# A deformable convolution with attention and experts: every second slot's copy out of PSUM on ScalarE

### What is the reference?

```python
x = x + conv(group_norm(x))            # deformable convolution: 8 groups of 32 channels, 9 points each,
                                       # bilinear samples: v[y0, x0] * (wy0 * wx0) + ... (four corners)
t = to_tokens(x)
t = t + attention(layer_norm(t))       # 8 heads: softmax over the places, eidetic = x_proj^T w, out = eidetic w
t = t + experts(layer_norm(t))         # 8 experts, the best 2 of each token, hidden width 512
```

```python
samp = gather(y0, x0) * (wy0 * wx0) + gather(y0, x0 + 1) * (wy0 * wx1) + ...
out = einsum('bhwgkc,bhwgk->bhwgc', samp, weights)
```

### What was edited?

A slot is lifted if its number within its image is odd and it belongs to image 0, or if that number is odd and under 46. For those slots ScalarE makes the copy (`lift`), behind its ramps of the same slot, and counts it on a semaphore of its own; VectorE leaves them out. TensorE's waits for copied slots become waits for both counts.

```diff
+def lifted(n):
+    slot = n % SLOTS
+    return slot % 2 == 1 and (n < SLOTS or slot < 46)
+
+LIFTED = [0]
+for _n in range(LAST):
+    LIFTED.append(LIFTED[-1] + lifted(_n))
...
+        def wait_taken(eng, slots):
+            eng.wait_ge(s.a_taken, slots - LIFTED[slots])
+            if LIFTED[slots]:
+                eng.wait_ge(s.a_lifted, LIFTED[slots])
...
             def contract(ig):
-                pe.wait_ge(s.a_taken, GROUP_SLOTS * (ig + 1))
+                wait_taken(pe, GROUP_SLOTS * (ig + 1))
...
                 elif at == 9:
-                    pe.wait_ge(s.a_taken, n - 1)
+                    wait_taken(pe, n - 1)
                 else:
-                    pe.wait_ge(s.a_taken, n - 2)
+                    wait_taken(pe, n - 2)
...
+            def lift(n):
+                bank = PRODUCT_BANK[n % GROUP_SLOTS]
+                first, m = first_column(n)
+                act.wait_ge(s.a_summed, n + 1)
+                act.activation(asb[:, :, :, first:first + m].rearrange("p x i m -> p i x m"),
+                               ps[:, bank:bank + 2, 0:GRID * m].rearrange("p i (m x) -> p i x m", x=GRID),
+                               ACT.Copy).then_inc(s.a_lifted, 1)
...
                         x_ramp(ch + 2, 1)
                         x_ramp(ch + 2, 2)
+                if lifted(n):
+                    lift(n)
                 if n % GROUP_SLOTS == 0 and n:
                     spread_out(n // GROUP_SLOTS - 1)
...
-                take(n)
+                if not lifted(n):
+                    take(n)
```

More of the change, by code:

```diff
@@ L104 @@
 rows_even rows_odd values_even values_odd
-x_away x_within x_ready y_away y_within y_ready a_summed a_taken out_summed out_copied
+x_away x_within x_ready y_away y_within y_ready a_summed a_taken a_lifted out_summed out_copied
 projected conv_added
```

### Where does the old version spend its time?

One profiled execution on the slowest core, in us unless ns is written; L12 is line 12 of the kernel. 1 busy time (PEld: TensorE's weight loads), 2 busy tenths in 40 slices (PEclk: granted clock), 3 DMA queues, 4 the chain that ended last, 5 costly groups with the idle time before them and its releaser, 6 DMA issues.

```text
span 1462.3 us, 50670 instructions
## 1 busy us (share of the span) xinstructions
PE 1083.4 (74%) x22444; PEld 852.9 (58%) x22444; DVE 949.8 (65%) x1715; ACT 692.9 (47%) x1315; POOL 700.7 (48%) x640
## 2 busy tenths in 40 slices
PE   4675968677877679977868689967877799784290
PEld 3554646564565568853756578844765588543290
DVE  5877787787687765577687755587787754346211
ACT  2754655565552546653553446653543466221060
POOL 2754655664444744475345734484446642301204
PEclk9697979998996889987887899985978899865596
DMA  6302121220002126411103236410012255101662
GB/s 159 86 21 50 60 50 61 51 75 22 21 22 73 57 77 180 137 53 27 41 17 90 81 94 168 118 45 26 22 37 82 69 169 157 34 24 44 199 188 56
DMA packets 150522, 111.09 MB, mean 76 GB/s; under 512 B 44009, under 2 KB 131874, under 8 KB 149794
## 3 DMA queue, kind: packets, MB, share of 16 engines
q1 hardware_dynamic: 146210, 99.47, 24.6%
q0 software_dynamic: 4096, 8.40, 1.9%
HBM read 84.17 MB, written 23.66 MB: 74 GB/s over the span
## 4 chain that ended last, share of the span: by engine, by line
PE 52%; DVE 28%; issue 7%; ACT 5%; DMA 3%; SPq 2%; POOL 2%; another core or an unknown queue 1%; DVEq 0%; POOLq 0%; ACTq 0%
PE ps L807 14%; PE ps L791 9%; DVE asb L1491 7%; PE ps L1036 6%; PE ps L1049 5%; PE ps L815 4%; DVE xsb L1472 3%; DVE ysb L1483 2%; DVE region L1716 2%; DMA ring<-in_L_ffn_W 2%; DVE x_tok L1732 1%; PE ps L764 1%; PE ps L905 1%; PE ps L942 1%; PE ps L941 1%
## 5 line engine op out<-in xcount | busy, mean ns | idle before, releaser
L1491 DVE COPY asb<-ps 128x960 f32<-128x960 f32 (+1 forms) x320 | 321.4, 1011 | 218.7 <-PE ps L807 144.5
L682 POOL TENSOR_TENSOR ysb<-ysb,rw 128x576 f32<-128x576 f32 x300 | 346.7, 1177 | 199.4 <-DVE ysb L1483 199.4
L791 PE MATMUL ps<-xsb,ysb 64*64 64x96 f32 x11008 | 339.4, 272 | 94.1 <-DVE asb L1491 49.6
L791 PEld LDWEIGHTS ps<-xsb,ysb 64*64 64x64 f32 x11008 | 283.6, 151 | 165.6 <-issue 88.7
L1178 ACT ACTIVATE xsb<-xsb,pick 128x576 f32<-128x576 f32 (+1 forms) x480 | 337.5, 753 | 5.2
L671 POOL TENSOR_TENSOR ysb<-rw,count 128x576 f32<-128x576 f32 (+1 forms) x150 | 178.8, 1192 | 307.5 <-PE ps L791 303.9
L807 PE MATMUL ps<-asb,vd 32*32 32x258 f32 x8192 | 203.9, 395 | 25.5 <-DVE asb L1491 13.6
L807 PEld LDWEIGHTS ps<-asb,vd 32*32 32x32 f32 x8192 | 128.6, 104 | 89.7 <-issue 57.7
L1187 ACT ACTIVATE osp<-ps 128x258 f32<-128x258 f32 x128 | 43.0, 444 | 283.4 <-PE ps L807 283.4
L1253 ACT ACTIVATE region<-ps,b_col 128x128 f32<-128x128 f32 x368 | 105.3, 371 | 114.7 <-PE ps L1036 114.7
L1472 DVE TENSOR_TENSOR xsb<-rw,count 128x576 f32<-128x576 f32 (+1 forms) x150 | 141.9, 946 | 0.0
(11 more groups left out here) (231 smaller groups left out, 1173.0 us busy)
## 6 DMA issues: line engine op xcount, KB each, us to landing
ring<-in_L_ffn_W SPq DMA_DIRECT2D x154, 256.0 KB
vd<-group_values SPq DMA_DIRECT2D x128, 128.0 KB, 2.7
asb<-in_L_ffn_W SPq DMA_DIRECT2D x30, 256.0 KB, 3.7
set_rows<-ring SPq DMA_DIRECT2D x4, 1376.0 KB, 5.5
rw<-set_rows SPq DMA_DIRECT2D x30, 172.0 KB, 3.6
group_values<-region SPq DMA_DIRECT2D x32, 128.0 KB, 3.7
region<-sorted_rows SPq DMA_DIRECT2D x8, 512.0 KB, 6.2
expert_rows<-region SPq DMA_DIRECT2D x8, 512.0 KB, 4.6
```

Of the source, the lines that this page charges most:

```text
L682: pl.tensor_tensor(ysb[:, ch % DEPTH, 0:sets, u, :], ysb[:, ch % DEPTH, 0:sets, NU - 1, :], rows_of(ig)[:, 2 + u, first:first + sets].rear ...
L791: last = pe.matmul(ps[64 * j:64 * j + 64, bank + i, NV * GRID * q:NV * GRID * (q + 1)], ysb[rows, ch % DEPTH, col, :, :].rearrange("p u y ...
L1491: dve.tensor_copy(asb[:, :, :, first:first + m].rearrange("p x i m -> p i x m"), ps[:, bank:bank + 2, 0:GRID * m].rearrange("p i (m x) -> ...
```

### What were the times without the change?

| what | value |
|---|---|
| median of 3 runs | 1471.0 us (1470.96 to 1477.82) |
| the profiled execution's own time | 1464.43 us |
| its span, and mean granted TensorE clock | 1462.3 us, 0.843 |
| TensorE busy | 1083.4 us (74%) |
| VectorE busy | 949.8 us (65%) |
| ScalarE busy | 692.9 us (47%) |
| GpSimd busy | 700.7 us (48%) |
| copies out of PSUM (line 1491), VectorE | 320, 321.4 us |

### What happened to the run time?

Change in run time: -2.0%.

The changed kernel takes 1443.15 us as the median of 9 runs (1436.95 to 1447.33), beside 1471.32 us before (10 runs); the ratio is 0.9798, with a 95% interval of 0.9777 to 0.9818. That is 28.2 us less.

The account below looks back on a forecast made before the run. The prediction saw the path running back and forth between TensorE and VectorE, with VectorE having little slack between contractions. It summed 1471 - 18 - 10 - 8 + 4 = 1439 us, range 1412 to 1463.

Parts of the forecast that it names:

- 107 us of VectorE's work: 109 of 320 copies, at 947 to 1151 ns each, leave VectorE: about 107 us, or 5 of its 29 us per group.
- ScalarE would make a copy in 0.85 to 1.0 us: For each lifted copy, ScalarE should need about as long as VectorE, estimated at 0.85 to 1.0 us.
- two engines emptying PSUM in turn: Products' waits for copies shrink as VectorE and ScalarE alternate: 18 us from 200 to 500 us, 10 us beyond.
- 8 of 36 us: Steps of preparation and attention that wait for VectorE give back perhaps 8 us, beside 18 and 10 us from copies.
- 18 of the 30.1 us: Between 200 and 500 us, products (line 791) wait 30.1 us for VectorE's copies; about 18 us of that should go.
- ScalarE's new waits: ScalarE's waits that come with the lifted copies were to add 4 us to the kernel's time.
- only from 200 us on: Copy waits were priced as 18 us saved from 200 to 500 us and 10 us in three later stretches of attention.

### Why was the prediction right in its time and wrong in its path?

The main cause of the measured outcome, 1471.3 us to 1443.2 us (ratio 0.9798), is VectorE's time. With the change as it is, but VectorE spending the time of each of the 109 lifted copies on a reduction that nothing reads (945 ns each), the kernel took 1472.1 us, where the change took 1448.7 us and the kernel before 1475.5 us on the same chip: four fifths of the gain went with it (ratios 0.9962 and 0.9809); in a first run on another chip it was two thirds (0.9933). TensorE's wait for copies stayed as short as in the change, and its wait for VectorE's other work grew by 9.8 us.

- **That 107 us of VectorE's work would go: near for the copies, missed for VectorE.** The copies fell by 102.0 us, from 321.4 to 219.4 us; all 109 are of the shorter form (947 ns), while the 107 us count the longer one (1151 ns) in. VectorE's busy time fell by only 47.1 us, above all because its ramp in y grew from 93.9 to 134.2 us.
- **That ScalarE would make a copy in 0.85 to 1.0 us: just missed.** It took 840 ns. The line through the two sizes that the estimate names, 442 ns for 258 elements and 1036 ns for 1024, gives 838 ns for the 768 of a lifted copy.
- **That two engines emptying PSUM in turn would bring the largest part of the sum: wrong, and this is the step that failed.** With ScalarE's copy made to wait for VectorE's copy of the slot before, so that the slots are copied one after the other again, the kernel still took 1453.7 us of the 1475.5 us before, beside 1448.7 us of the change: this costs 0.45% of a gain of 1.91%, with intervals that overlap. In the change's trace the copies of the two engines ran at the same time for 7.0 us in all. The larger part of the gain is that VectorE comes earlier to its other work, which the sum priced at 8 of 36 us.
- **That 18 of the 30.1 us that the products wait for VectorE's copies between 200 and 500 us would go: mis-sized.** That wait fell to 4.0 us, but 15.7 us came up as a wait for ScalarE's copies, which leaves 10.4 us; the stretch with the same matmuls became 7 us shorter in the traces.
- **That ScalarE's new waits would cost 4 us: mis-sized.** TensorE waits 34.6 us for ScalarE's copies, which stand in ScalarE's order behind its ramps and its side work, and its wait for ScalarE's other work rose from 30.2 to 45.1 us. The first takes the place of waits for VectorE's copies (63.2 us before, 15.5 after), the second is new. Another order of ScalarE did not give this back: with the copy put in front of the two ramps the wait for the copies fell to 16.6 us, while the wait for the ramps rose from 8.1 to 26.1 us, and the kernel took 1456.0 us (0.9861).
- **That the waits for copies give back time only from 200 us on: a term left out.** Image 0, whose slots begin at 55 us, was priced from 200 us on. Lifting in image 0 alone brought 0.98% (1464.7 us beside 1478.5 us), lifting in the later images alone 1.15% (1462.1 us). The first 40 slots became 4.7 us shorter in the trace.
- **Where the freed time reached TensorE: not in the sum, and in part open.** Beside the change, the kernel with VectorE's time given back has TensorE wait as long for copies (52.3 us, and 55.1 in the change), but 9.8 us longer for VectorE's other work, 14.2 us longer for GpSimd, above all its ramps, and 11.0 us shorter for ScalarE's other work. In that trace TensorE is also busy 14.0 us longer for the same matmuls, at a mean granted clock of 0.831 in place of 0.848, a mean over the two levels of 1.2 and 2.4 GHz. In another trace of the same kernel, at 0.840, it is busy only 3.2 us longer, while the waits are 9.5 us longer. On one chip the clock was 0.844 to 0.848 in the change and 0.827 to 0.838 in the kernel before; whether it follows from the order of the work or only went with it, and how much of the gain it carries, no run here tells.

So the total came out at 4 us from the forecast of 1439 us in part by luck, as terms missed on both sides: the waits for copies gave back less and ScalarE's new ones cost more than the sum had them, and the slots before 200 us and VectorE's earlier start on its other work gave what the sum did not hold or held too small.

The Trainium skill, in its page Perfetto Trace Analysis (section Optimizing Scalar/DVE Operations), says that moving some work from VectorE to ScalarE may make sense where VectorE is saturated. Here the move paid (1471.3 to 1443.2 us), though VectorE was not busy throughout: between 200 and 500 us it was busy 233 of 300 us before, and 37.7 of its 67 idle us stood in front of the first copies of a group, which wait for the contraction.

### What carries over to other kernels?

An engine with a long in-order program can be the limit without being busy all the time and without the wait in front of TensorE bearing its name: price what its other work gains from coming earlier, and not only the waits that name the moved instruction. Test it by giving the engine its time back on something that nothing reads, which tells freed time from a shorter way out of PSUM. Expect a wait that is taken from one in-order engine to come up again at the engine that got the work.

### What was not expected of the hardware?

VectorE's ramp in y takes 0.41 to 0.46 us when GpSimd is idle and up to 2.5 us when it starts inside one of GpSimd's subtractions or multiplications for `ysb`. Before, 20 of 160 ramps took over 0.6 us (33.0 us in all); after, 64 did (92.0 us in all), and each of these began inside such a GpSimd instruction and ended 0.28 us or more behind it. The 7 that began inside an indirect DMA's instruction on GpSimd took 0.45 to 0.52 us. One chunk in the kernel before, in the timelines of GpSimd and of VectorE (start us, us, what):

```profile
190.85 1.05 POOL L671 TENSOR_TENSOR ysb<-rw,count 128x512 f32<-128x512 f32 x1 [8.15 <-PE ps L791]
190.80 0.96 DVE L1491 COPY asb<-ps 128x768 f32<-128x768 f32 x1
191.68 0.77 DVE L1472 TENSOR_TENSOR xsb<-rw,count 128x512 f32<-128x512 f32 x1
192.37 0.41 DVE L1483 TENSOR_SCALAR ysb<-ysb 128x512 f32<-128x512 f32 x1
```

and the same chunk after:

```profile
185.99 1.55 POOL L688 TENSOR_TENSOR ysb<-rw,count 128x512 f32<-128x512 f32 x1 [7.63 <-PE ps L808]
185.95 0.69 DVE L1499 TENSOR_TENSOR xsb<-rw,count 128x512 f32<-128x512 f32 x1
186.56 1.27 DVE L1510 TENSOR_SCALAR ysb<-ysb 128x512 f32<-128x512 f32 x1
```

Before, VectorE had a copy to make when a slot's products were done, and GpSimd's subtraction ran meanwhile. After, that copy is ScalarE's, so VectorE and GpSimd start on the next chunk at the same event (185.95 and 185.99 us): GpSimd's subtraction took 1.55 us in place of 1.05, and the ramp, begun inside it, 1.27 us in place of 0.41 and ended some 0.3 us behind it. The Trainium skill, in its page SBUF — State Buffer (section "SBUF: two separate sides"), says that VectorE and GpSimd share a pair of SBUF ports as an exclusive lock: of a GpSimd instruction and a VectorE instruction that is in a mode with two ports, or has two SBUF inputs while GpSimd's reads SBUF, the one that starts first holds the pair to its end, and the other waits. The long ramps agree with that: each of the 64 ended behind the GpSimd instruction inside which it began. Whether the ramp runs in such a mode no run here shows.

No sign was seen that ScalarE and VectorE slow each other at PSUM: the 19 of ScalarE's copies that ran while VectorE copied took 830 ns on the mean, all 109 took 840 ns, and VectorE's copy of 768 numbers took 950 ns before and 952 ns after. The overlaps are short, 7.0 us in all.
